# Spread fields stored with one source row for each partition

### Which function is being tuned?

```python
def _L0_rec_ref(inputs, w0, w1, w2, b0, b1, b2):   # inputs 512 x 39 x 16, 128 maps a layer
    x0 = inputs
    xk = inputs
    ...
    for idx, (W, b) in enumerate(params):
        z = jnp.einsum('bhd,bkd,hks->bsd', x0, xk, W) + b[None, :, None]
        z = jax.nn.relu(z)
        if idx != n_layers - 1:
            half = z.shape[1] // 2
            xk = z[:, :half, :]
            direct.append(z[:, half:, :])
        else:
            direct.append(z)
    logit = jnp.sum(jnp.concatenate(direct, axis=1), axis=-1)
    return logit
```

### What was edited?

Before, the spread fields lie in memory with 16 rows a chunk, each field row eight times, and the source of a load has a step of 0 through which each row is read eight times, for 128 partitions. After, the host stores 128 rows a chunk, and a load reads each of them once. The size of the stored array rises by a factor of eight; the bytes that a load moves, its destination and its place in the queue stay.

```diff
-COPIES = 16 // 2
...
             def load_spread(c, par, q):
-                base = x_spread[c, 0:1, 4 * q:4 * q + 4, :]
-                src = bass.AP(tensor=base.tensor, offset=base.offset,
-                              ap=[[TILES * COLS, 2 * COPIES], [0, HALF // COPIES], [1, 4 * COLS]])
-                sp.dma_start(field_spread[:, par, 4 * q:4 * q + 4, :], src).then_inc(spread_loaded[par][q], 16)
+                sp.dma_start(field_spread[:, par, 4 * q:4 * q + 4, :],
+                             x_spread[c, :, 4 * q:4 * q + 4, :]).then_inc(spread_loaded[par][q], 16)
...
-    x_spread = np.repeat(pair.transpose(0, 2, 1, 3), COPIES, axis=1)
+    x_spread = np.repeat(pair.transpose(0, 2, 1, 3), HALF, axis=1)
```

### What does the profiler show before the change?

The page is one execution under the profiler, slowest core; times in us unless marked ns, Lnnn a source line. Parts: engine busy times, 40 slices in busy tenths (PEclk is TensorE's granted clock), DMA queues, the critical chain, the costliest instruction groups (busy, mean ns, idle before and its releaser), DMA issues.

```text
span 614.7 us, 7442 instructions
## 1 busy us (share of the span) xinstructions
PE 572.0 (93%) x1952; PEld 370.9 (60%) x1952; DVE 510.2 (83%) x471; ACT 339.8 (55%) x372; POOL 453.3 (74%) x196
## 2 busy tenths in 40 slices
PE   2677849999999999999999999999999999999977
PEld 0354536666666666666666666666666666666644
DVE  2659838989888998989898898988899898989854
ACT  1435444746475574746566474647557474656632
POOL 0263745969879696978969696987969697896965
PEclk9799969999999999999999999999999999999989
DMA  8994999999699695959789595959869595970000
GB/s 275 232 290 126 230 286 228 286 245 267 152 275 203 209 230 182 229 134 278 171 244 229 184 227 162 255 132 277 200 213 224 188 227 138 277 167 0 1 2 34
DMA packets 17406, 121.55 MB, mean 198 GB/s; under 512 B 2058, under 2 KB 2058, under 8 KB 5108
## 3 DMA queue, kind: packets, MB, share of 16 engines
q1 hardware_dynamic: 16992, 120.59, 76.8%
q10 hardware_dynamic: 404, 0.84, 0.5%
HBM read 120.90 MB, written 0.52 MB: 198 GB/s over the span
## 4 chain that ended last, share of the span: by engine, by line
PE 85%; DMA 11%; DVE 1%; issue 1%; ACT 1%; SPq 1%; ACTq 0%
PE z L438 85%; DMA field_spread<-w2s 5%; DMA fields<-x_fields 4%; DMA field_spread<-w0s 2%; SPq L197 1%; ACT hi L481 1%; DVE w_lo L317 0%; DVE exact L262 0%; DVE raw L262 0%; DVE d_raw L262 0%; DVE sums L308 0%; ACT maps L496 0%; ACT z L504 0%; ACTq L529 0%; SPq L191 0%
## 5 line engine op out<-in xcount | busy, mean ns | idle before, releaser
L373 POOL TENSOR_TENSOR lo<-raw,hi 128x1024 fp32r<-128x1024 f32 x192 | 453.1, 2395 | 155.9 <-ACT hi L481 141.7
L481 ACT ACTIVATE hi<-raw 128x1024 fp32r<-128x1024 f32 x192 | 203.2, 1059 | 135.1 <-DVE raw L262 130.4
L438 PE MATMUL z<-exact,w_exact 128*128 128x512 f32 (+2 forms) x544 | 258.4, 600 | 11.8 <-DVE exact L262 11.8
L262 DVE TENSOR_TENSOR raw<-field_spread,maps 128x1024 f32<-128x1024 f32 x192 | 228.2, 1215 | 35.8 <-ACT maps L496 23.8
L438 PE MATMUL z<-hi,w_hi 128*128 128x512 f32 (+1 forms) x480 | 211.0, 440 | 26.0 <-ACT hi L481 26.0
L438 PE MATMUL z<-lo,w_hi 128*128 128x512 f32 (+1 forms) x480 | 178.4, 463 | 1.0 <-POOL lo L373 1.0
L438 PE MATMUL z<-hi,w_lo 128*128 128x512 f32 (+1 forms) x448 | 178.8, 399 | 0.0
L438 PEld LDWEIGHTS z<-exact,w_exact 128*128 128x128 f32 (+2 forms) x544 | 104.2, 192 | 94.5 <-issue 70.5
L438 PEld LDWEIGHTS z<-hi,w_hi 128*128 128x128 f32 (+1 forms) x480 | 91.4, 190 | 61.8 <-issue 22.4
L438 PEld LDWEIGHTS z<-lo,w_hi 128*128 128x128 f32 (+1 forms) x480 | 90.6, 189 | 54.4 <-issue 38.3
L262 DVE TENSOR_TENSOR exact<-field_spread,maps 128x1024 f32<-128x1024 f32 x96 | 116.6, 1214 | 2.4 <-DMA field_spread<-x_spread 2.4
(11 more groups left out here) (11 smaller groups left out, 22.4 us busy)
## 6 DMA issues: line engine op xcount, KB each, us to landing
field_spread<-x_spread SPq DMA_DIRECT2D x80, 1024.0 KB, 16.0
fields<-x_fields SPq DMA_DIRECT2D x16, 1280.0 KB, 7.8
fields<-x_fields SPq DMA_DIRECT2D x16, 768.0 KB, 4.6
field_spread<-w1s SPq DMA_DIRECT2D x1, 896.0 KB, 14.7
field_spread<-w2s SPq DMA_DIRECT2D x1, 896.0 KB, 30.9
field_spread<-w0e ACTq DMA_DIRECT2D x1, 585.0 KB
out<-sums SPq DMA_DIRECT2D x2, 256.0 KB, 2.1
w_exact<-w1e SPq DMA_DIRECT2D x1, 384.0 KB, 16.6
```

Source lines behind the costliest of these rows:

```text
L262: nc.vector.tensor_tensor(ring, spread[0:rows, 2 * k:2 * k + tiles, :], by[0:rows, :].unsqueeze(1).to_broadcast([rows, tiles, COLS]), ALU. ...
L373: nc.gpsimd.tensor_tensor(lo[0:rows, slot % LO_RING, :, :], raw[0:rows, raw_slot % RAW_RING, :, :], hi[0:rows, slot % HI_RING, :, :].bitca ...
L438: mm = nc.tensor.matmul(z[layer][:, :], w[0:rows, :], part[0:rows, :], start=(step == 0 and p == 0), stop=(step == len(order) - 1 and p == ...
L481: nc.scalar.activation(hi[0:rows, slot % HI_RING, :, :], products, ACT.Copy).then_inc(hi_ready, 1)
```

### How long did it take before?

| | before |
|---|---|
| median of 3 runs | 617.9 us (617.33 to 618.14) |
| profiled execution, its own time | 616.5 us |
| span of its profile | 614.7 us |
| TensorE (PE) busy | 572.0 us, 93% |
| VectorE (DVE) busy | 510.2 us, 83% |
| GpSimd (POOL) busy | 453.3 us, 74% |
| ScalarE (ACT) busy | 339.8 us, 55% |
| transfers of the main load queue | 120.59 MB, 76.8% of 16 engines |
| spread parts: count, size, median time to landing | 80, 1024 KB, 16.0 us |

### What was predicted before the run?

The opening was taken as bound by transfers, the rest by TensorE. Savings of 9 us at the first wait and some 9.5 at the second, with a little slow clock, summed to 18.5 to 19.5 us: forecast 599 us, range 593 to 609.

### Faster or slower?

The kernel now needs 3.9% less time.

The changed kernel takes 593.8 us (592.8 to 594.9, 4 runs) against 617.9 us: a ratio of 0.9612, with a 95% interval of 0.9588 to 0.9635. The profiled execution took 594.9 us, its span is 593.1 us (before 614.7). So the spans differ by 21.6 us and the medians by 24.1: the profiled execution of before was 1.4 us quicker than its median, that of after 1.1 us slower.

The account below looks back on a forecast made before the run.

Parts of the forecast that it names:

- loads hidden behind matmuls: From 85 us on the chain is unbroken matmuls; faster loads there don't move the end, so nothing is gained.
- Two separate waits: Ahead of 85 us, transfer waits of 30.89 and 25.17 us, each behind a 5.24 MB spread load; together 18.5 to 19.5 us.
- the first wait: Weights of layer 2 land 9 us earlier, near 39.5 us; layer 2 starts near 45.5 us; nearly all 9 us kept.
- the second wait: Fields of chunk 2, behind chunk 1's spread load: 7.3 MB in 19.3 us instead of 28.9; some 9.5 us saved.
- the rate: Spread loads move 380 GB/s instead of 229, so each takes 13.8 us instead of 22.9: 9.1 us less.
- remnant of the stall: Of TensorE's idle from 76 to 84 us, all but a remnant goes, some 9.5 us.
- the slow clock: TensorE's clock falls to half (0.50) with the idle from 76 to 84 us; a little of this goes too.
- The reason given for the slow rate: Spread loads move 229 GB/s because the source has each run read eight times, not because of the 8 KB written per partition.
- The way in which it could have been slower: 128 rows 40 KB apart read at 200 GB/s: each load 3.3 us longer, twice on the chain, 624 us; slower: 5%.

### Why was the prediction right, and where it was short?

**The main cause.** The gain is made in the first 100 us, by two transfer waits. One queue loads the weights of layer 2 behind the spread fields of chunk 0, and the fields of chunk 2 behind the spread fields of chunk 1. Before, the spread loads moved 229 GB/s with full transfer engines; after, 422. TensorE is idle for 19.4 us less in the first 100 us, and the profiled span is 21.6 us shorter. With only the spread loads of chunks 0 and 1 changed (10 of 80 parts, the later ones still at 219 to 231 GB/s) the kernel took 594.4 us, within 0.6 us of that with all of them changed (593.8, executions from 592.8 to 594.9).

**That loads hidden behind matmuls would bring nothing: right.** A round of the steady part takes 35.1 us before and after, while the share in which the transfer engines are busy falls there from 0.85 to 0.52. From 100 to 500 us TensorE is without a gap in both.

**Two separate waits, 9 us for the weights of layer 2 and about 9.5 us for the fields of chunk 2: right in kind, the second too small.** The load of chunk 1, which stands behind the first wait, was issued 9.7 us earlier (at 44.79 us, before 54.48), and the fields of chunk 3, behind the second, 21.7 us earlier (76.71, before 98.41): 12.0 us for the second wait. With the load of chunk 0 changed alone the profiled span was 605.0 us, 9.7 below the 614.7 of before, and the wait for the fields of chunk 2 stood on the chain as long as ever (25.84 us, before 25.17); by the medians that load brought 7.6 us (610.3 against 617.9). That the weights would land 9 us earlier, and that nearly all of this would be kept, met the time and not the course: they landed 13.4 us earlier (35.0 us, before 48.5), and then the matmuls and products of layers 1 and 0 decided when the load of chunk 1 went out. So the first gain depends on TensorE's clock in these layers: with the same loads, in an execution in which the clock rose 5.9 us earlier, the first wait brought 12.0 us too.

**The step that was short is the rate.** The forecast took 380 GB/s for a spread load from a stretch in which the last weights and fields landed, though another stretch, with the fields of chunk 2, had moved 411; it ran at 422. At 422 a spread load takes 12.4 us, not 13.8 as forecast, and the 7.3 MB up to the fields of chunk 2 need 17.4 us, not 19.3; from the first issue at 44.79 us that ends at 62.2, and in the trace ScalarE copies these fields at 62.57. (The copy waits for the first of their two parts only, so the sum is rough.) By then TensorE still had work from layer 2 and from the beginning of layer 1, so no remnant of the stall was left where one had been kept in the sum. The clock belongs to the same term: before, the granted clock is 0.84, 0.50, 0.50 and 0.88 in the four stretches from 76 to 92 us, in and behind 10.5 us without a matmul (74.5 to 85.0), and the matmuls behind them took 0.63 us each until 89 us and 0.40 from there; after, the clock is 1.00 there. By an estimate from these numbers the slow clock cost 1.5 us of those 4, which with the idle of 10.5 us makes the 12.0. The sum of the forecast was 18.5 to 19.5 us; the spans show 21.6 and the medians 24.1. The forecast range of 593 to 609 us was met narrowly: the median is 593.8, and two of the four executions (592.8 and 592.9) lie under it.

**The reason given for the slow rate, that each run (the 8 KB that a part takes from one source row) is read eight times, was too coarse.** With each run read four times by four neighbouring partitions, through a source of the same three-part form, the loads moved 422 GB/s and the kernel took 596.4 us. With each run read only twice, but by partitions four apart that advance side by side, they moved 229 GB/s and the kernel took 616.0 us. So it isn't the count, and it isn't the form of the source: what the slow kernels have in common, and no quick one has, is that two groups of four partitions read one run. Eight neighbouring partitions make up two such groups. The forecast didn't suffer from this, since with each run read once nothing is shared at all. The Trainium skill, page DMA: Bandwidth & Descriptors, section The descriptor swizzle, says that in a transfer to 128 partitions four neighbouring partitions belong to one transfer engine. By that the slow kernels are those in which two engines read the same bytes; the two kernels agree with groups of four, but no row here names the engine of a packet. Whether the two groups would be free of this if they came to the run at different times, and what in the memory holds them up, wasn't tried.

**The way in which it could have been slower, that 128 rows 40 KB apart come out of memory worse: wrong.** Eight times as many distinct bytes are read at 422 GB/s. The Trainium skill, page DMA: Bandwidth & Descriptors, section Bandwidth, gives 425 GB/s as measured for a 16 MB load that GpSimd issued, by one core alone; the 422 to 424 here, for parts of 1 MB that SyncE issued one behind the other, agree with it.

### What carries over to other kernels?

When a load keeps all transfer engines full and yet moves far fewer bytes a second than its neighbours in the trace (229 against 383 to 411 GB/s here), look at its source, not at its size: a broadcast in which four neighbouring partitions share a run cost none of the rate here, one in which eight share it cost 46% of it. Storing each row for four partitions (32 rows a chunk, 596.4 us) brings nearly all that storing 128 does (593.8 us), with a quarter of the array, and what is missing lies in TensorE's clock in the first 32 us, not in the loads. And where TensorE fills the steady rounds, as it does here, price such a change at the waits of the start-up, by what stands behind the slow load in its queue; in the steady rounds it was worth nothing.

### What was not expected of the hardware?

Two reads of a run from neighbouring groups of four partitions cost as much as eight in a row: 229 GB/s both times, and 422 with four reads inside one group.

The four executions of the changed kernel come in two pairs 2 us apart (592.8 and 592.9, 594.8 and 594.9 us). Only one of them was profiled, but beside the profile of the same loads with the source written in another way it shows where such a difference can arise: ahead of 22 us. Twelve matmuls of the first layer took 6.38 us in the profile of the changed kernel (594.9 us) and 4.26 us in the other (592.6 us). The long run of matmuls then began 2.27 us later (25.71 and 23.44 us) and was equally long in both (543.04 us). A single matmul of this group took 0.63 us in one and 0.39 to 0.40 in the other.

The column of the granted clock says 1.00 from 16 to 20 us in both, but for the slower one that is no reading. The list of clock levels kept in its trace begins only at 19.9 us, with 1.00, and in the other at 14.0 us; a time for which the list has nothing counts as 1.00 in the column. At 19.9 us the matmuls of one kind quicken from 1.06 to 0.59 us. In the kernel before, 0.63 us is what a matmul took at 26 us, where the list has 0.50. So these matmuls ran at the lower level, 1.2 GHz, and the clock rose 5.9 us later than in the other execution, although the first matmul started at about the same time (10.33 and 10.15 us). Two more kernels without the two waits fit: with the first two loads alone changed the list begins at 19.0 us, and that execution took 594.3 us; with four reads of each run it begins at 21.8 us, and the time was 597.0 us. Why the clock rose at different times stays open.
